# Another order of scores, maximum blocks and sums inside an attention step

### What does this kernel compute?

```python
q = (x @ Wq + bq).reshape(b, t, N_HEADS, D_HEAD).transpose(0, 2, 1, 3)
...
q = _rope(q)
k = _rope(k)
scale = jnp.float32(np.sqrt(D_HEAD))
scores = jnp.einsum('bhtd,bhsd->bhts', q, k) / scale
causal = jnp.tril(jnp.ones((t, t), dtype=bool))
scores = jnp.where(causal, scores, -jnp.inf)
probs = jax.nn.softmax(scores, axis=-1)
attn = jnp.einsum('bhts,bhsd->bhtd', probs, v)
out = attn.transpose(0, 2, 1, 3).reshape(b, t, N_HEADS * D_HEAD)
return out @ Wo + bo
```

### Which lines change?

The first two scores of a step now stand together at its head, with the first part of the blocks between them and the sums. The other three parts of the blocks stand after the sums: one directly behind them, and the last two each behind a score. No instruction is added or taken away; in the steps without blocks the order stays as it was.

```diff
                 scores(L, g, u, 0)
+                scores(L, g, u, 1)
                 max_blocks(0)
-                scores(L, g, u, 1)
-                max_blocks(1)
                 if u >= LAG:
                     sums(L, g, u - LAG, new)
                 elif not new:
                     sums(L, g - 1, NSTEP + u - LAG, False)
-                max_blocks(2)
+                max_blocks(1)
                 if u in rows_at and (more or not rows_at[u][0]):
                     max_rows(L, g + rows_at[u][0], rows_at[u][1])
                 scores(L, g, u, 2)
-                max_blocks(3)
+                max_blocks(2)
                 if not more and u >= OUT_STEP:
                     out_stages(L, u - OUT_STEP, EARLY)
                 scores(L, g, u, 3)
+                max_blocks(3)
```

### What does the profiler show before the change?

The page is one execution under the profiler, slowest core; times in us unless marked ns, Lnnn a source line. Parts: engine busy times, 40 slices in busy tenths (PEclk is TensorE's granted clock), DMA queues, the critical chain, the costliest instruction groups (busy, mean ns, idle before and its releaser), DMA issues.

```text
span 1186.3 us, 21383 instructions
## 1 busy us (share of the span) xinstructions
PE 1058.6 (89%) x6240; PEld 370.1 (31%) x6240; DVE 859.1 (72%) x2294; ACT 695.4 (59%) x1368; POOL 166.2 (14%) x323
## 2 busy tenths in 40 slices
PE   6699988888888899897999889888888999899996
PEld 3122222222222223473222222222222224445544
DVE  6988999899989983346979998898899853400402
ACT  2144677677777778743236777677677768521320
POOL 6100002001100221221100111002011300100000
PEclk9555999999999999997558999999899989999998
DMA  5740101001010000006200010100001000000000
GB/s 193 225 164 1 30 14 35 15 28 34 1 42 8 27 1 1 1 3 197 88 1 14 29 35 2 41 14 21 15 28 34 1 2 1 1 0 1 19 0 18
DMA packets 37707, 41.07 MB, mean 35 GB/s; under 512 B 4208, under 2 KB 35952, under 8 KB 37488
## 3 DMA queue, kind: packets, MB, share of 16 engines
q1 hardware_dynamic: 36080, 32.79, 8.9%
q10 hardware_dynamic: 1536, 7.29, 1.6%
HBM read 26.03 MB, written 13.63 MB: 33 GB/s over the span
## 4 chain that ended last, share of the span: by engine, by line
PE 62%; DVE 25%; ACT 7%; issue 4%; DMA 1%; SPq 1%; ACTq 0%; POOL 0%; POOLq 0%; DVEq 0%
PE OT L640 20%; PE MX L595 13%; PE ST L622 10%; DVE maxp L1027 10%; DVE MX L1032 9%; PE ST L820 9%; ACT work L885 6%; PE MX L757 2%; PE MX L704 2%; PE ST L771 1%; DVE maxp L1032 1%; PE ST L809 1%; PE MT L604 1%; PE ST L552 1%; PE OT L749 1%
## 5 line engine op out<-in xcount | busy, mean ns | idle before, releaser
L885 ACT ACTIVATE work<-ST 128x512 f32<-128x512 f32 (+1 forms) x1152 | 578.0, 576 | 261.4 <-PE ST L622 257.7
L1027 DVE TENSOR_REDUCE maxp<-MX 128x1 f32<-128x512 f32 x768 | 476.5, 683 | 49.1 <-PE MX L595 48.5
L640 PE MATMUL OT<-work,Vq 128*32 128x512 f32 (+3 forms) x2560 | 311.8, 570 | 1.9 <-POOL work L460 1.9
L595 PE MATMUL MX<-Kn,Qn 48*128 48x512 bf16 (+3 forms) x768 | 239.3, 386 | 44.1 <-DVE maxp L1032 17.7
L1032 DVE CUSTOM_DVE_ANT_0 MX<-MX,later 128x384 f32<-128x384 f32 (+3 forms) x512 | 234.4, 525 | 22.7 <-PE MX L595 19.1
L622 PE MATMUL ST<-Qn,Kn 51*128 51x512 bf16 (+3 forms) x768 | 208.9, 372 | 23.9 <-ACT work L885 21.3
L595 PE MATMUL MX<-Kr,Qr 48*128 48x512 bf16 (+3 forms) x512 | 159.4, 389 | 8.5 <-DVE maxp L1027 6.6
L622 PE MATMUL ST<-Qr,Kr 51*128 51x512 bf16 (+3 forms) x512 | 139.3, 364 | 17.9 <-ACT work L885 15.9
L595 PEld LDWEIGHTS MX<-Kn,Qn 48*128 48x128 bf16 x768 | 58.3, 96 | 234.6 <-DVE maxp L1027 123.9
L820 PE MATMUL ST<-work,W 128*128 128x512 f32 x256 | 110.2, 592 | 0.0
L457 POOL TENSOR_TENSOR waited<-mhalf 128x4 f32<-128x4 f32 x96 | 19.0, 198 | 562.5 <-ACT work L885 562.5
(11 more groups left out here) (111 smaller groups left out, 602.9 us busy)
## 6 DMA issues: line engine op xcount, KB each, us to landing
Kr<-k_all SPq DMA_DIRECT2D x64, 96.0 KB, 2.3
Qn<-q_all SPq DMA_DIRECT2D x48, 96.0 KB, 2.2
Kn<-k_all SPq DMA_DIRECT2D x48, 96.0 KB, 2.4
W<-pack ACTq DMA_DIRECT2D x1, 3658.0 KB, 15.5
q_all<-O SPq DMA_DIRECT2D x8, 384.0 KB, 2.7
k_all<-O SPq DMA_DIRECT2D x8, 384.0 KB, 3.3
q_all<-O SPq DMA_DIRECT2D x8, 256.0 KB, 3.0
k_all<-O SPq DMA_DIRECT2D x8, 256.0 KB, 3.3
```

Source lines behind the costliest of these rows:

```text
L595: mm = pe.matmul(dst, Q[p0:p0 + MROW, a, at + i * P:at + (i + 1) * P], K[p0:p0 + MROW, a, k * CH:k * CH + width], start=True, stop=True)
L640: mm = pe.matmul(OT[32 * j:32 * j + 32, t0:CH], Vq[:, tile, j, :], probs[:, u % SLOTS, j, col:col + CH - t0], start=(tile == 0), stop=(u i ...
L885: act.activation(probs[:, u % SLOTS, j, 0:WIDTH[u]], ST[:, (4 * u + j) % RING, 0:WIDTH[u]], ACT.Exp).then_inc(s_exp, 1)
L1027: dve.reduce_max(maxp[:, c % 2, 4 * i + j:4 * i + j + 1, k], MX[:, b % RING, :], AX_X).then_inc(s_red, 1)
```

### How long did it take before?

| what | value |
|---|---|
| time, median of 3 runs | 1187.4 us (1181.26 to 1188.65) |
| the profiled execution's own time | 1188.14 us |
| its span | 1186.3 us |
| TensorE (PE) busy | 1058.6 us, 89% of the span |
| VectorE (DVE) busy | 859.1 us, 72% |
| ScalarE (ACT) busy | 695.4 us, 59% |
| chain that ended last, by engine | PE 62%, DVE 25%, ACT 7%, issue 4% |
| its main lines | sums L640 20%, blocks L595 13%, scores L622 10%, reductions L1027 10%, masked reductions L1032 9% |
| mean granted TensorE clock | 0.916 of full speed |

### What was expected?

The prediction took a loop through the score ring, not one busy engine, to set the steady attention steps. Odd steps +27 us and even steps -11 us summed to +16 us, about 1204 us, range 1186 to 1222.

### What happened to the run time?

The edit cost 2.4% of the run time.

The changed kernel took 1217.67 us, median of 4 runs (1208.66 to 1234.12), beside 1188.03 us before. The ratio is 1.0236, with a 95% interval of 1.015 to 1.0323: slower by 2.4%.

What follows compares the result with a forecast made beforehand.

Steps and rivals of the forecast that it cites:

- Odd steps: Attention steps whose first block is odd: 2.55 becomes about 2.85 us; some 90 plain ones gain 0.3 us each, +27 us.
- The loop: Score ring in attention steps: sums end, score 2, its exponential on ScalarE, then score 1 of the next step; sets the period.
- Even steps: Attention steps whose first block is even: 2.82 becomes about 2.55 us; some 40 plain ones lose 0.27 us each, -11 us.
- Steps with masked blocks: Attention steps with masked blocks: said to be held by VectorE, so nothing was counted there.
- The strongest way to the other side: VectorE hides odd steps' delay, masked steps gain, even steps' 11 us remain: about 1174 us; faster by over 1% given 0.14.

### Why was the prediction right in its time and wrong in its main cause?

The prediction said slower, 1204 us with a range of 1186 to 1222, and the kernel took 1217.7 us. The direction and the range held. The reason given was that steps of attention whose first maximum block is odd get longer. The order of work is only the smaller part of the slowdown, and that the total came near is partly luck: a sum that was too high for the order stood in for a clock that the prediction had left out.

**The main cause is TensorE's clock.** The new order gathers the waits for VectorE around one step of each quad, the one that fetches the row maxima, into a single pause. In six of the eight quads two waits of 0.50 and 0.56 us, one on either side of the sums, became one of 1.36 to 1.43 us behind them; in the last quad of each layer a single wait of 1.27 us grew to 1.57 us. Behind that pause the granted clock fell to its lower level in five of eight quads, for 61 us in all, where before it had fallen there in one, for 10 us. Three kernels show it from three sides. With the old order kept in that step and the one before it, and the new order everywhere else, the kernel took 1193.9 us. With the new order in those two steps alone it took 1207.8 us, though they are only 0.6 us longer per quad at full clock. With the new order everywhere and 24 idle matmuls put into the pause it took 1191.0 us, while the steps themselves stayed as long as in the changed kernel.

**How the 27 us divide.** The mean times are 1187.9 us before and 1214.7 us after. Twice the missing share of the clock times the run's length is the time at the lower level, 197 us and 250 us. A line through 59 executions of all six kernels, each kernel with its own level and all with one slope, gives 0.34 us lost for each us at the lower level. So 53 us x 0.34 = 18 us are the clock's, and 9 us are left for the order of work; the steps at full clock, added up, gave 6 to 9 us for that. The filled kernel agrees: 65 us less at the lower level than the changed one is 22 us, and it was 23 us faster. So do the other two: with the old order kept in the two steps the line leaves 7 us to the order and nothing to the clock, with the new order in these two alone 1 us to the order and 19 us to the clock.

**Odd steps: right mechanism, mis-sized sum.** The prediction held that in an odd step a block now delays score 2, with it that score's exponential, then score 1 of the next step and the next sums, by 0.3 us in each of 90 plain steps (steps without masked blocks): +27 us. The loop is there: single odd steps went from 2.50 to 2.83 us between the starts of their sums. But measured so, the 90 steps grew by 0.06 us on average at full clock (2.79 to 2.85 us), 5 us together. They were not alike: of the 15 in a quad five grew by 0.32 us, four by about 0.1 us, and six became shorter by up to 0.30 us. One of the six took 3.47 us before, and TensorE waited twice for VectorE in it:

```profile
788.18 0.39 PE L595 MATMUL MX<-Kn,Qn 48*128 48x512 bf16 x1 [0.29 <-DVE maxp L1027]
...
788.78 0.39 PE L595 MATMUL MX<-Kn,Qn 48*128 48x512 bf16 x1 [0.21 <-DVE maxp L1027]
```

After the change this step took 3.25 us and shows no such wait. That fits VectorE, busy 101.68 of 112 us, getting ahead during the steps that became longer. So 2.50 us was the price of the odd steps that did not wait for VectorE, while the mean of their kind was 2.79 us. The prediction took its 2.55 us from one step of the timeline, and by the step table that one (step 27) is not plain: three of its four blocks are masked.

**Even steps: right, and nearly in full.** A loss of 0.27 us a step in some 40 steps was forecast, 11 us. The 32 of them that have four blocks went from 2.84 to 2.55 us, 9 us together.

**Steps with masked blocks: the step of the prediction that failed.** It counted nothing there because VectorE sets their length. At full clock the steps that it left out (masked ones and those with two blocks) grew by 1.6 us a quad, some 10 us in all. How such a gain is shared out among neighbouring steps depends on where a step is cut: cut at other scores, the odd steps hold between -3 and 18 us and the steps left out the remainder, while the sum over a quad stays at +1.0 to +1.4 us. What cost more was missed altogether: one of these steps holds the wait for the row maxima, the order of blocks and sums decides whether this wait is one piece or two, and the clock fell behind the one piece. The page before showed a mean clock of 0.916, and the prediction had no term for it.

**The strongest way to the other side** was that odd steps hide the delay behind VectorE and the kernel gets faster, about 1174 us. The first part of it was largely true: the odd steps gave most of the delay back. But the masked steps did not gain, and without the clock the change would still have been a small loss: about 9 us by the fit above, and 1191 us with the pause filled.

Open: what lowered the clock to 0.910 when only eleven odd steps of each quad were reordered, and why the clock falls behind the same pause in some quads and not in others.

### What carries over to other kernels?

When instructions of an in-order engine change places, list not only which steps get longer but where the waits collect: here two waits of about half a microsecond on either side of the sums cost little, while the wait in one piece cost the clock for the next steps in most quads. Take a step's price from the mean over all steps of its kind, since one short step in a timeline may be short only because its neighbour waited. If a pause for another engine can't be moved, giving TensorE some idle matmuls is a cheap test of whether the clock is what it costs.

### What did the runs show of the hardware?

Behind single pauses of TensorE of 1.26 to 1.57 us, at the step with the row maxima, the granted clock fell to the lower level in 14 of 20 cases over the six kernels profiled, for 3 to 20 us. Where the same wait stood in two pieces of 0.50 and 0.56 us it fell in none of 18 cases, and where the pause was filled with matmuls in none of 8. Shorter pauses were followed by falls too: in the middle quads of each layer TensorE waits 0.68 to 1.26 us for ScalarE a few steps earlier (step 14), and in 12 of these 24 cases the clock fell in that step or the next; in the other 24 quads, where the longest wait there is 0.43 us, it fell in none. What decides between the cases with a fall and those without is not shown. Runs of one kernel differ with the clock: the changed kernel took 1208.7 us at a mean clock of 0.903 and 1222.1 us at 0.889. A busy share hides this: in the 22 us behind the pause TensorE was busy 21.24 us at a clock of 0.54 with 105 matmuls, and 19.28 us at 1.00 with 150.
